# Token routing in five groups, and expert rows returned to their tokens beside the passes, in a two-block transformer kernel

### Which function is being tuned?

```python
# block 0: x = x + window_attention(xn) * silu(ternary_ffn(xn)),   xn = layernorm(x)
# block 1, xn = layernorm(x):
...
        Tq = _cheb(xq)
        Tk = _cheb(xk)
        Tv = Tk * v[:, :, :, None, :]
        kv_prefix = jnp.cumsum(Tv, axis=2)
        ks_prefix = jnp.cumsum(Tk.sum(axis=-1), axis=2)
...
        logits = flat @ router_w.T + router_b
        topk_vals, topk_idx = jax.lax.top_k(logits, TOP_K)
        topk_w = jax.nn.softmax(topk_vals, axis=-1)
        for e in range(n_exp):
            cw = jnp.sum(jnp.where(topk_idx == e, topk_w, 0.0), axis=-1)
            y = jax.nn.gelu(flat @ w1[e].T + b1[e], approximate=False)
            y = y @ w2[e].T + b2[e]
            out = out + y * cw[:, None]
        out = out.reshape(b, s, h) + hidden_states
        return _layernorm(out, ln_w, ln_b)
...
    x = x + s * g        # g = silu(moe(xn)), s = the Chebyshev attention
```

### Which lines change?

The zero fill of the sorted result buffer is left out, and that of the sorted input buffer writes rows of 130 words: 128 of data and one at either end, which carries the row's destination (token and choice). Routing is done in five groups of tiles, and rows are sent from step 18 on. The loops of the attention pipeline from step 16 on are written out. The passes start one Chebyshev step sooner. After each pass, the vector engine takes the destinations from the loaded rows, and GpSimd scatters the pass's 4 x 128 result rows to a buffer in token order, `ytok`, three scatters in each pass from the third on, the rest behind the last pass; padding rows are dropped by a bounds check. The result is then read with eight plain DMAs. The tail is a regular pipeline of eight units with three buffers; the layer norm's weight and bias are applied on GpSimd, one unit at a time.

```diff
+ROW = C + 2
+RING = 7
+LOADS = 3
+PER_STEP = 3
 PASSES = (2 * B * T - E) // SLOT + E
-LEAD = 4
+LEAD = 3
 AHEAD = 3
 LAST = 96
-GROUPS = [(0, 14), (14, 28), (28, 32)]
+GROUPS = [(0, 10), (10, 18), (18, 24), (24, 28), (28, 32)]
+SENDS = {18: (2, 1), 19: (2, 1), 20: (2, 1), 21: (2, 1), 22: (2, 1), 23: (2, 1), 24: (2, 0),
+         26: (2, 1), 27: (2, 1), 28: (2, 1), 29: (2, 1), 30: (2, 1), 31: (2, 1), 32: (1, 1)}
...
-GATE = 4
-ROUNDS = [(0, 5), (5, 6), (6, 7), (7, 8)]
+DEEP = 3
...
-            for buf, sem_, zeros in ((xbuf, s_zeroed, zero_sb[:, :]), (ybuf, s_y_zeroed, zero_sb[:, :].bitcast(F32))):
-                for i in range(BLOCKS):
-                    sp.dma_start(buf[SLOT * i:SLOT * i + SLOT, :].rearrange("(k p) c -> p k c", p=P),
-                                 zeros.unsqueeze(1).to_broadcast([P, BLK, zeros.shape[1]])).then_inc(sem_, 16)
+            for i in range(BLOCKS):
+                sp.dma_start(xbuf[SLOT * i:SLOT * i + SLOT, :].rearrange("(p k) c -> p k c", k=BLK),
+                             zero_sb[:, :].unsqueeze(1).to_broadcast([P, BLK, ROW])).then_inc(s_zeroed, 16)
...
             def load_rows(i):
 
-                after(sp, s_rows_transposed, i - 1)
+                after(sp, s_rows_transposed, i - LOADS + 1)
+                after(sp, s_dest, i - LOADS + 1)
                 place = sp.value_load(owner[0:1, 1, i:i + 1], min_val=0, max_val=BLOCKS - 1)
-                sp.dma_start(xin[:, i % 2, :, :], xbuf[bass.ds(place * SLOT, SLOT), :].rearrange("(k p) c -> p k c", p=P)).then_inc(s_rows_in[i % 2], 16)
-
-            def store(i):
-
-                sp.wait_ge(s_y_copied, i + 1)
-                place = sp.value_load(owner[0:1, 1, i:i + 1], min_val=0, max_val=BLOCKS - 1)
-                sp.dma_start(ybuf[bass.ds(place * SLOT, SLOT), :].rearrange("(k p) c -> p k c", p=P), ysb[:, i % 2, :, :]).then_inc(s_rows_out[i % 2], 16)
+                sp.dma_start(xin[i % LOADS], xbuf[bass.ds(place * SLOT, SLOT), :].rearrange("(p k) c -> p k c", k=BLK)).then_inc(s_rows_in[i % LOADS], 16)
+
+            def fetch(n):
+
+                sp.dma_start(yg[:, n, :, :].rearrange("p k c -> p (k c)"),
+                             ytok[0:2 * B * T, :].rearrange("(p n r) c -> p n (r c)", p=P, n=TAUS)[:, n, :]).then_inc(s_gathered[n], 16)
 
+            for i in range(RING):
+                sp.wait_ge(s_rows_out[i], 16 * BLK * len(range(i, PASSES, RING)))
+            for n in range(TAUS):
+                fetch(n)
...
-                    for g in range(3):
+                    for g in range(len(GROUPS)):
                         if i == 2 * GROUPS[g][0]:
                             pool.wait_ge(s_slots, g + 1)
                     pool.wait_ge(xn1_stored.sem, 4 * (n + 1))
-                    nc.gpsimd.indirect_dma_start(xbuf, bass.IndirectOffsetOnAxis(ap=slots[:, k, n:n + 1], axis=0), x16[:, n, :], None).then_inc(s_scattered, 16)
+                    nc.gpsimd.indirect_dma_start(xbuf, bass.IndirectOffsetOnAxis(ap=slots[:, k, n:n + 1], axis=0), x32[:, n, k:k + ROW - 1], None,
+                                                 element_offset=k).then_inc(s_scattered, 16)
...
-            def low_parts(i):
-
+            def low_part(i, f):
+
+                pool.wait_ge(s_gelu, 2 * (FB * i + f) + 2)
+                after(pool, s_pass_done, i - 1)
+                nc.gpsimd.tensor_tensor(hid[i % 2][:, 1, f, :], gel[f], hid[i % 2][:, 0, f, :], ALU.subtract).then_inc(s_low, 1)
+
+            def scatter(j):
+
+                i, k = j // BLK, j % BLK
+                if k == 0:
+                    pool.wait_ge(s_dest, i + 1)
+                    pool.wait_ge(s_y_copied, i + 1)
+                nc.gpsimd.indirect_dma_start(ytok, bass.IndirectOffsetOnAxis(ap=dest[:, i, k:k + 1], axis=0), ysb[:, i % RING, k, :], None,
+                                             bounds_check=2 * B * T - 1, oob_is_err=False).then_inc(s_rows_out[i % RING], 16)
+
+            def deviation(n):
+
+                tiles = slice(B * n, B * n + B)
+                pool.wait_ge(s_spread, B * (n + 1))
+                nc.gpsimd.tensor_tensor(rstd2[:, 0, tiles], mv2[:, tiles, 1], eps2_sb[:, tiles], ALU.add).then_inc(s_rstd2, 1)
+                pool.wait_ge(s_rstd2, 2 * n + 1)
+                nc.gpsimd.tensor_tensor(rstd2[:, 1, tiles], rstd2[:, 0, tiles], half_sb[:, 0:1].to_broadcast([P, B]), ALU.pow).then_inc(s_rstd2, 1)
+
+            def affine(n):
+
+                y = y2[n % DEEP]
+                pool.wait_ge(s_normed, B * (n + 1))
+                nc.gpsimd.tensor_tensor(y, y, lnw_sb[:, :].unsqueeze(1).to_broadcast([P, B, C]), ALU.mult).then_inc(s_affine, 1)
+                pool.wait_ge(s_affine, 2 * n + 1)
+                nc.gpsimd.tensor_tensor(y, y, lnb_sb[:, :].unsqueeze(1).to_broadcast([P, B, C]), ALU.add).then_inc(s_affine, 1)
+
+            for n in range(8):
+                step(Tile(0, n))
+            with pool.Fori(2, 4) as t:
+                for k in range(4):
+                    step(Tile(t, k))
+            for n in range(16, NT + 2):
+                if n == min(SENDS):
+                    pool.wait_ge(s_zeroed, 16 * BLOCKS)
+                step(Tile(0, n), *SENDS.get(n, (0, 0)))
+            send(3)
+            step(Tile(TAUS, 2))
+            send(6)
+            step(Tile(TAUS, 3))
+            send(2)
+            step(Tile(TAUS, 4))
+            step(Tile(TAUS, 5))
+            send(2 * NT - sent[0])
+            sent_back = 0
+            for i in range(PASSES):
                 pool.wait_ge(s_keys, keys_steps(i + LEAD) + 4)
                 for f in range(FB):
-                    pool.wait_ge(s_gelu, 2 * (FB * i + f) + 2)
-                    after(pool, s_pass_done, i - 1)
-                    nc.gpsimd.tensor_tensor(hid[i % 2][:, 1, f, :], gel[f], hid[i % 2][:, 0, f, :], ALU.subtract).then_inc(s_low, 1)
-
-            def gather(n):
-
-                for k in range(2):
-                    for b in range(B):
-                        nc.gpsimd.indirect_dma_start(yg[:, n, k, b * C:b * C + C], None, ybuf,
-                                                     bass.IndirectOffsetOnAxis(ap=slots[:, k, B * n + b:B * n + b + 1], axis=0)).then_inc(s_gathered[n][k], 16)
-
-            def deviation(k):
-
-                lo, hi = ROUNDS[k]
-                tiles = slice(B * lo, B * hi)
-                pool.wait_ge(s_spread, B * hi)
-                nc.gpsimd.tensor_tensor(rstd2[:, 0, tiles], mv2[:, tiles, 1], eps2_sb[:, tiles], ALU.add).then_inc(s_rstd2, 1)
-                pool.wait_ge(s_rstd2, 2 * k + 1)
-                nc.gpsimd.tensor_tensor(rstd2[:, 1, tiles], rstd2[:, 0, tiles], half_sb[:, 0:1].to_broadcast([P, B * (hi - lo)]), ALU.pow).then_inc(s_rstd2, 1)
-
-            for n in range(8):
-                step(Tile(0, n))
-            with pool.Fori(2, 6) as t:
-                for k in range(4):
-                    step(Tile(t, k))
-            pool.wait_ge(s_zeroed, 16 * BLOCKS)
-            for n in range(8):
-                step(Tile(6, n), 2, 1)
-            step(Tile(TAUS, 0), 2, 1)
-            step(Tile(TAUS, 1), 0, 1)
-            step(Tile(TAUS, 2))
-            step(Tile(TAUS, 3))
-            send(10)
-            step(Tile(TAUS, 4))
-            send(6)
-            step(Tile(TAUS, 5))
-            send(2 * NT - sent[0])
-            for i in range(PASSES):
-                low_parts(i)
-            pool.wait_ge(s_rows_out[0], 16 * ((PASSES + 1) // 2))
-            pool.wait_ge(s_rows_out[1], 16 * (PASSES // 2))
-            for n in range(6):
-                gather(n)
-            deviation(0)
-            gather(6)
-            deviation(1)
-            gather(7)
-            deviation(2)
-            deviation(3)
+                    low_part(i, f)
+                    if i >= 2 and f < PER_STEP:
+                        scatter(sent_back)
+                        sent_back += 1
+            for j in range(sent_back, BLK * PASSES):
+                scatter(j)
+            for n in range(TAUS):
+                deviation(n)
+                if n:
+                    affine(n - 1)
+            affine(TAUS - 1)
...
-                if c == NT - 1:
-                    sum_rows(0)
...
+            weigh_rows(0)
+            weigh_rows(1)
+            for n in range(TAUS):
+                if n + 2 < TAUS:
+                    weigh_rows(n + 2)
+                normalise(n)
+                if n:
+                    tangent(n - 1)
+            tangent(TAUS - 1)
...
+            for n in range(16, NT + 6):
+                step(Tile(0, n), {17: 0, 25: 1, 31: 2, 35: 3}.get(n))
+                if n in (23, 29, 33):
+                    choose({23: 1, 29: 2, 33: 3}[n])
+            choose(4)
+            place(4)
             owners()
...
+            def destinations(i):
+
+                at = xin[i % LOADS]
+                dve.wait_ge(s_rows_in[i % LOADS], 16 * (i // LOADS + 1))
```

(218 more changed lines are left out.)

35 lines of the change are left out of this document (5 added, 30 removed).

### What does the profiler show before the change?

One profiled execution on the slowest core, in us unless ns is written; L12 is line 12 of the kernel. 1 busy time (PEld: TensorE's weight loads), 2 busy tenths in 40 slices (PEclk: granted clock), 3 DMA queues, 4 the chain that ended last, 5 costly groups with the idle time before them and its releaser, 6 DMA issues.

```text
span 746.2 us, 22128 instructions
## 1 busy us (share of the span) xinstructions
PE 588.5 (79%) x7081; PEld 388.2 (52%) x7081; DVE 586.5 (79%) x1523; ACT 478.6 (64%) x1179; POOL 399.4 (54%) x625
## 2 busy tenths in 40 slices
PE   1799999999899999996135789999888998777521
PEld 0466666666566666665112466666666666443200
DVE  4688888888988788886269888888888888993296
ACT  0477667766576566673022699999999997444463
POOL 3134444444444777772776254444555553677882
PEclk9999999999999899997555699999999999777555
DMA  9999999950000000000121123333333331122141
GB/s 210 351 291 286 289 290 288 287 147 0 0 0 1 19 25 18 18 24 5 35 89 61 57 72 121 122 114 115 125 119 123 117 111 46 51 52 53 42 112 47
DMA packets 126475, 80.84 MB, mean 108 GB/s; under 512 B 10936, under 2 KB 117312, under 8 KB 126400
## 3 DMA queue, kind: packets, MB, share of 16 engines
q1 hardware_dynamic: 121264, 70.89, 31.9%
q0 software_dynamic: 5136, 9.02, 4.5%
HBM read 18.85 MB, written 49.55 MB: 92 GB/s over the span
## 4 chain that ended last, share of the span: by engine, by line
PE 26%; DVE 22%; ACT 18%; issue 17%; POOL 12%; DVEq 2%; DMA 1%; SPq 1%; ACTq 0%; POOLq 0%
POOL experts_sb L572 8%; PE m_ps L1098 4%; ACT rot L739 4%; DVE mneg L1212 3%; ACT pexp L741 3%; PE p_ps L1052 3%; ACT vd L741 3%; PE e_ps L1110 2%; PE e_ps L900 2%; ACT vd L664 2%; DVE rot L1254 2%; ACT early L717 2%; PE m_ps L886 2%; PE p_ps L1075 2%; DVE rot L1256 1%
## 5 line engine op out<-in xcount | busy, mean ns | idle before, releaser
L1212 DVE TENSOR_REDUCE mneg<-m_ps 128x4 bf16<-128x512 f32 x128 | 84.7, 683 | 15.9 <-PE m_ps L886 15.6
L623 ACT ACTIVATE pexp<-e_ps 128x512 f32<-128x512 f32 x128 | 73.2, 600 | 36.0 <-PE e_ps L919 33.5
L572 POOL DMA_INDIRECT experts_sb<-ybuf,slots x64 | 64.0, 1000 | 28.3 <-issue 19.0
L1098 PE MATMUL m_ps<-xs,wb 128*128 128x512 f16 x276 | 75.4, 383 | 2.1 <-ACT xs L749 2.1
L509 POOL DMA_INDIRECT xbuf<-x,slots x64 | 64.2, 1004 | 16.9 <-issue 15.5
L1061 PE MATMUL yq_ps<-kv,tri_sb 128*128 128x360 f32 x128 | 51.9, 534 | 13.5 <-DVE pr L1466 10.7
L517 POOL COPY xn_all<-early 128x128 f32<-128x128 f32 (+1 forms) x32 | 12.9, 402 | 89.9 <-DVE early L1222 89.8
L900 PE MATMUL e_ps<-early 128*128 128x256 bf16 x256 | 51.2, 281 | 4.8 <-DVE early L1297 3.9
L936 PE MATMUL yq_ps<-pexp,vd 128*32 128x128 f32 x512 | 51.1, 291 | 0.2
L566 POOL TENSOR_TENSOR pexp<-rot,pexp 128x512 f16<-128x512 f32 x24 | 27.3, 1157 | 41.2 <-DVE kv L1441 25.8
L916 PE MATMUL e_ps<-qt,early 32*64 32x128 f16 x512 | 45.6, 225 | 0.0
(11 more groups left out here) (221 smaller groups left out, 1965.2 us busy)
## 6 DMA issues: line engine op xcount, KB each, us to landing
xbuf<-zero_sb SPq DMA_DIRECT2D x71, 256.0 KB, 4.0
ybuf<-zero_sb SPq DMA_DIRECT2D x71, 256.0 KB, 3.6
wb<-experts_sb SPq DMA_DIRECT2D x46, 256.0 KB, 2.3
xs<-xbuf SPq DMA_DIRECT2D x23, 256.0 KB, 2.7
ybuf<-vd SPq DMA_DIRECT2D x23, 256.0 KB, 2.2
experts_sb<-in_experts_w SPq DMA_DIRECT2D x8, 512.0 KB, 7.4
x_all<-in_x SPq DMA_DIRECT2D x8, 256.0 KB, 5.4
xbuf<-x,slots POOLq DMA_INDIRECT x64, 2.3
```

Of the source, the lines that this page charges most:

```text
L572: nc.gpsimd.indirect_dma_start(yg[:, n, k, b * C:b * C + C], None, ybuf, bass.IndirectOffsetOnAxis(ap=slots[:, k, B * n + b:B * n + b + 1] ...
L623: nc.scalar.activation(pexp[:, j, :, :], e_ps[j % 2][:, :, :], ACT.Exp, scale=float(D) ** -0.5).then_inc(exp_ready.sem, 1)
L1098: last = nc.tensor.matmul(u_ps[f % 2], wb1[:, i % 2, f, a, :], xg16[:, i % 2, b, :], start=k == 0, stop=k == len(PARTS) - 1)
L1212: nc.vector.tensor_reduce(mneg[:, n.batch, j // 2, (j % 2) * NG:(j % 2) * NG + NG], m_ps[j % 2][:, :, :], AX.X, ALU.max, negate=True).then ...
```

### What were the times without the change?

| | before |
|---|---|
| median of 3 runs | 746.97 us (742.71 to 748.08) |
| the profiled execution | span 746.2 us |
| PE busy | 588.5 us (79%) |
| DVE (vector) busy | 586.5 us (79%) |
| ACT (scalar) busy | 478.6 us (64%) |
| POOL (GpSimd) busy | 399.4 us (54%) |
| chain that ended last | PE 26%, DVE 22%, ACT 18%, issue 17%, POOL 12% |
| DMA from the zeroing of the two buffers | 2 x 71 transfers of 256 KB |

### What did the forecast say?

The prediction took the end to be bound by the gathers. With 12 to 13 us saved in the tail and the seam coming out even, the sum was about 735 us, range 722 to 748.

### Did it help?

Run time went up by 16.1%.

The changed kernel takes 865.35 us (median of 4 runs, 862.11 to 865.71) against 744.84 us of the kernel before (median of 4 runs, 741.58 to 748.08): ratio 1.161, 95% interval 1.156 to 1.166. It is 120 us slower.

What follows compares the result with a forecast made beforehand.

Steps and rivals of the forecast that it cites:

- three scatters just fit beside it: In a 9.1 us pass, GpSimd's low parts take 4.6 us and three scatters add 3.8 us, so they just fit.
- The gathers: At the kernel's end, 64 indirect gathers after the last store, 92 us with waits, bind it; the change removes them.
- The 29 scatters left behind the last pass: After the passes, these take about 37 us; the plain reads follow under the last Chebyshev steps.
- The tail: After Chebyshev, eight units with fill and drain come to about 60 us, 12 to 13 us saved.
- A unit of the tail: Sum and statistics 1.95 us, deviation 2.3, centring and gate 1.4 follow one another, about 5.9 us.
- TensorE, put at 6.2 us a unit at the low clock: In the tail, TensorE needs some 6.2 us per unit at the low clock.
- The seam between attention and Chebyshev: Savings from the shorter wait and earlier first pass balance the costs of routing groups and sends; it comes out even.
- The vector engine's wait for GpSimd: At the seam, a 10.5 us wait; smaller pieces and fewer sends following save 8 us.
- two more routing groups: Set against the seam's savings, they cost the busy vector engine about 6 us.
- The 4 us for sends in six more attention steps: Sends lower the vector engine's busy share from 88% to 82%, 0.5 to 1 us a step, 4 us lost.
- The way named for the other side: Bounds-checked scatter takes 1.6 us, passes stretch 1 us each, attention loses twice the feared amount: 757 us; slower by over 1%: 0.06.

### Why was the prediction wrong?

The forecast was 735 us, faster by 12 us; the kernel takes 865 us, slower by 120 us. The main cause is one wait in the instruction queue of SyncE. The change lets each row load wait until the vector engine has read the destinations of an earlier pass, and it puts that reading at the end of the vector engine's step. The loads of expert weights for the next pass stand behind the row load in the same queue. They went out only after the vector engine's step had ended, and the last of them landed 4.6 us after it; TensorE waited about 4 us for them in nearly every pass (83.7 us in 20 waits), and a step went from 9.1 to about 15.3 us (276.3 us for 18 steps). With the destinations read one step earlier and nothing else changed, the kernel took 757.3 us for 865.4. With the wait alone added to the kernel before, it took 856.2 us (one run) for 746.0, and TensorE waited 71.1 us in 20 waits for the same load.

- **The step that failed: a pass stays at 9.1 us because three scatters just fit beside it.** GpSimd's work was added up, 4.6 us of low parts and 3.8 us of scatters. That sum did fit: in the kernel whose scatters stand behind the low parts, a step takes 9.1 us and GpSimd is busy 83% of it. The forecast left out the other queues. The diff showed a new wait on SyncE ahead of the row load, what signals it, and where that stands in the vector engine's step. Following that one semaphore would have given a chain of vector step, row issue, weight issue, landing and matmul, which cannot overlap with the step before.
- **Fitting is also a matter of when.** With the wait out of the way, a step took 10.05 us, as the scatters between the low parts moved these onto small operations of the vector engine: a 128x16 operation took 1.20 us for 0.17. With the scatters behind the low parts instead, a step took 9.1 us and the kernel 737.1 us, 1.2% faster than the kernel before. So the placing of the scatters costs 20 us. The vector engine's work per step was 9.8 us with the first placing and 8.4 with the second; TensorE's waits for delayed low parts (14.4 us in all) went with it, and their share was not measured by itself. The Trainium skill's page "SBUF — State Buffer", section "SBUF: two separate sides", has it that the port pair shared by VectorE and GpSimd is an exclusive lock held for a whole instruction, taken by a vector operation in a two-port mode, or by one with two SBUF inputs against a GpSimd operation that reads SBUF. The trace agrees in that the small held operations end within 0.1 us of GpSimd's (504.31 and 504.26 us). It does not show in which mode the 128x16 operation, which has one input, ran, and a held 128x4 operation is recorded as starting 0.14 us ahead of GpSimd's.
- **The gathers were the right target.** 64 gathers behind the last store, 92 us with the waits before them, went out of the end. The 29 scatters left behind the last pass took 37.6 us, for 37 forecast, and lay with the plain reads nearly under the last Chebyshev steps. From the end of Chebyshev to the end of the kernel it came to 68.1 us for 74.8.
- **The tail was mis-sized: 12 to 13 us forecast, 6.7 measured.** A unit of the tail (four tiles) was put at about 5.9 us (its three terms add up to 5.65) and took 7.03 us. Sum and statistics came out as forecast (1.9 us for 1.95) and the deviation shorter (1.7 for 2.3), but the centring and the gate took 3.4 us for 1.4, because GpSimd's two 128x512 operations held up the vector engine's (1.64 us for 0.69, 1.22 for 0.16). With these two on the vector engine a unit took 5.48 us, although that engine then does more; 1.0 us of that gain is a wait for GpSimd that the two operations now fill. TensorE, put at 6.2 us a unit at the low clock, was busy 3.4 us at a granted clock of 0.77.
- **The seam between attention and Chebyshev was mis-sized the other way: even forecast, 4.8 us gained.** Two of its terms came out. The vector engine's wait for GpSimd fell from 10.5 to 2.7 us (8 forecast), and up to that wait the vector engine was busy 6.1 us longer (297.9 for 291.8 us; 6 forecast for two more routing groups). The 4 us for sends in six more attention steps are not there: its idle time up to that wait is 68.0 us for 70.8. They had been read from a lower busy share in a stretch with sends, 82% for 88%; the changed kernel sends from 185 us on and is at 87% and 86% in the same two stretches.
- **The way named for the other side was not the one.** It was a scatter of 1.6 us. Scatters took 0.99 us and started 1.27 us apart, nearly as the gathers (1.25). It was to give 757 us; by its own terms (1 us in each of 21 passes and 4 us more in attention) it gives 760, and neither comes near 865. That 757.3 us was later measured with the destinations read earlier is chance: no scatter of 1.6 us was in it.

Clock: in the stretch of the passes the granted clock was 1.00 before and 0.83 in the changed kernel, 0.50 (the lower of its two levels, 1.2 GHz) in the 5 us after a stall, where three matmuls took 1.4 us for 0.81. TensorE was busy 10.6 us in a step for 8.2 with the same matmuls, so by estimate some 2.4 us of a step go with the clock; with the 4.2 us of waiting that is about the 6.2 us that a step grew. The lower clock goes with the stalls: with the destinations read earlier it was 1.00 again from 450 to 630 us.

### What carries over to other kernels?

For each wait that a diff adds, ask what signals it, when in its step that happens, and what stands behind the wait in the same queue; a transfer that nobody changed can be held by it. A sum of busy times says whether work fits on its engine, not whether it can be done at that moment, so look also at which operations of the vector engine the moved GpSimd work will meet. When the compute engines become less busy together, look for a serial chain through a queue.

### What did the runs show of the hardware?

Not expected was how hard a short vector operation is hit: one of 128x16 that takes 0.17 us lasted 1.20 us, and one of 128x4 lasted 1.35 us for 0.46, when they ran beside a 1.17 us GpSimd operation. The operations beside it that did not suffer are the reduction (1.40 us with and without) and those that read PSUM (0.90 us). GpSimd's own 128x512 operation grew too where a vector operation was already running, 1.66 us for 1.27. An indirect scatter beside the vector engine's work stayed at 0.99 us.
